# A graph kernel: edge rows gathered in input order into one table, and the sort placed between the operations of the dense rounds

### What does this kernel compute?

```python
h = x @ node_W.T + node_b + (drone_feat @ drone_W.T + drone_b)[batch]
for W, a_s, a_d, cb, g, lb in layers:                 # two layers
    xh = (h @ W.T).reshape(N, H, C)
    alpha_s = jnp.sum(xh * a_src[None], axis=-1)
    alpha_d = jnp.sum(xh * a_dst[None], axis=-1)
    e = jax.nn.leaky_relu(alpha_s[src] + alpha_d[dst], NEG_SLOPE)
    m = jax.ops.segment_max(e, dst, num_segments=N)
    ex = jnp.exp(e - m[dst])
    s = jax.ops.segment_sum(ex, dst, num_segments=N)
    alpha = ex / (s[dst] + 1e-16)
    out = jax.ops.segment_sum(xh[src] * alpha[:, :, None], dst, num_segments=N)
    h = h + jax.nn.relu(layer_norm(jnp.mean(out, axis=1) + b, g, lb))
x = _layernorm(x + h @ out_W.T + out_b, axis=-1)
# then four message steps (bond matrices, segment sum, GRU), and a last layer norm
```

### Which lines change?

Three things are rearranged.

- GpSimd starts when the keys are loaded. It gathers the x rows of both ends of the edges in input order (392 indirect DMAs) into rows of 65 words, whose last word is `src`. Each block of 28 places is written to a DRAM table `edge_x`. After the sort, one gather of 196 indirect DMAs takes whole rows in sorted order. The gather of `src` and the two sorted gathers from `x` are gone. The exchange of the lists through DRAM stands in the queue before the last block of the 392.
- The sort no longer stands ahead of the dense rounds. It is a generator whose operations DVE issues between the operations of the first 32 rounds; the 14 transposes are issued by PE in rounds 9 to 22, into PSUM bank 2. These rounds are unrolled (33 instead of 9). The last decoding steps wait for round 30.
- In the logits of layer 0 ACT copies the two halves of each block's rows into `stage`, where SP issued a DMA before. `flags(1)`, which needs the payload, moves from ahead of the scan of layer 0 to ahead of the logits of layer 1, and the scan's steps lie in `stage` there. Some buffers move between `r1`, `r2` and `r3`.

```diff
--- before.py
+++ after.py
@@ -36,10 +36,12 @@
 EB = T // BT
 QB = BT // 4
 PAY = 2 + BONDF
+XROW = 2 * XF + 1
...
 GRU0, DSTB = 19, -(-T * XF // 512)
+TURN0, TURNS, DECODE, AHEAD = 9, 14, 30, 32
...
         edge_tab = dram("edge_tab", (EP, PAY), F32)
+        edge_x = dram("edge_x", (EP, XROW), F32)
         sort_s = dram("sort_s", (EP, PAY), F32)
...
+        r1 = sb("r1", T * XROW)
...
@@ -324,56 +328,30 @@
         lay_i = lay_i.bitcast(I32)
         lay_g, lay_h = (r3[:, 4096 + i * 512:4608 + i * 512].bitcast(I32) for i in range(2))
         odd = r3[:, 5120:5121]
-        s_turn, s_turned, s_dv = sem("s_turn"), sem("s_turned"), sem("s_dv")
+        s_turn, s_turned, s_read, s_dv = sem("s_turn"), sem("s_turned"), sem("s_read"), sem("s_dv")
+        rows_x = r1[:].rearrange("p (t c) -> p t c", c=XROW)
         n_dv = [0]
-        turns = [0]
-
-        def chain_dv(dve, ins):
+
+        def sorted_so_far(dve):
+            dve.wait_ge(s_dv, n_dv[0])
+
+        def counted(ins):
             ins.then_inc(s_dv, 1)
             n_dv[0] += 1
-
-        def sort_start(dve):
+
+        def edge_lists(dve):
 
             v = nc.vector
-            keyf, mag = lay_f[:, 0:2 * T], lay_g[:, 0:2 * T]
-            edge_i, gray, bit = lay_h[:, 0:T], lay_i[:, 0:P], lay_i[:, P:P + 7 * P // 7]
             dve.wait_ge(ld_keys, 32)
+            v.tensor_copy(rows_x[:, :, 2 * XF].bitcast(I32), src_t)
...
+            v.tensor_copy(pay_si[:, :, 1], dst_t).then_inc(pay_ready, 1)
...
+                sorted_so_far(dve)
                 v.tensor_tensor(olo, lo, hi, ALU.min)
-                chain_dv(dve, v.tensor_tensor(ohi, lo, hi, ALU.max))
+                yield
+                counted(v.tensor_tensor(ohi, lo, hi, ALU.max))
                 cur[0] = 1 - cur[0]
-
-            def turn(sign):
-
...
-                dve.sem_inc(s_turn, 1)
-                turns[0] += 1
-                dve.wait_ge(s_turned, turns[0])
...
+            def turned(n, sign):
+
                 o = pair[1 - cur[0]].rearrange("p (g c) -> p g c", g=4)
-                i = ps[:, turns[0] % 2, :].rearrange("p (g c) -> p g c", g=4)
+                i = ps[:, 2, :].rearrange("p (g c) -> p g c", g=4)
+                dve.wait_ge(s_turned, n + 1)
                 if sign is None:
-                    chain_dv(dve, v.tensor_copy(o, i))
+                    m = v.tensor_copy(o, i)
                 else:
-                    chain_dv(dve, v.tensor_tensor(o, i, sign.unsqueeze(1).broadcast_to([P, 4, P]), ALU.mult))
+                    m = v.tensor_tensor(o, i, sign.unsqueeze(1).broadcast_to([P, 4, P]), ALU.mult)
+                m.then_inc(s_read, 1)
+                dve.wait_ge(s_read, n + 1)
...
             for kk in range(1, 9):
                 for width in [1 << j for j in range(kk, 0, -1)]:
-                    exchange(width, width == 1 << kk)
-            for kk in range(1, 8):
-                turn(turn_sign[:, kk - 1, :])
-                for width in [1 << j for j in range(kk, 0, -1)]:
-                    exchange(width, False)
-                turn(None)
-                for width in [1 << j for j in range(8, 0, -1)]:
-                    exchange(width, False)
+                    yield from exchange(width, width == 1 << kk)
+            for n in range(TURNS):
+                sorted_so_far(dve)
+                dve.sem_inc(s_turn, 1)
+                yield "turn"
+                turned(n, turn_sign[:, n // 2, :] if n % 2 == 0 else None)
+                yield
+                for width in [1 << j for j in range(n // 2 + 1 if n % 2 == 0 else 8, 0, -1)]:
+                    yield from exchange(width, False)
             assert cur[0] == SORTED
+            sorted_so_far(dve)
             dve.sem_inc(lists_sorted, 1)
-            dve.sem_inc(s_turn, 1)
-
-            dve.wait_ge(ld_lists, 32)
+            yield "lists"
...
+            v.tensor_copy(idx_s, idx[:, 1, 1:T + 1]).then_inc(lists_read, 1)
...
-        def sort_pe(pe):
-            tr = nc.tensor.transpose
-            cur, moves = 1, sum(range(1, 9))
-            for n in range(14):
-                cur = (cur + moves) % 2
-                pe.wait_ge(s_turn, n + 1)
-                for g in range(4):
-                    if n % 2 == 0:
-                        t = tr(ps[:, (n + 1) % 2, g * P:(g + 1) * P], pair[cur][:, g * P:(g + 1) * P], ident)
-                    else:
-                        t = tr(ps[:, (n + 1) % 2, g * P:(g + 1) * P], pair[cur][:, g * P:(g + 1) * P], ident)
-                t.then_inc(s_turned, 1)
-                moves = 1 + (n // 2 + 1 if n % 2 == 0 else 8)
-            pe.wait_ge(s_turn, 15)
+        def sort_turn(pe, n):
+
+
+            cur = (1 + sum(range(1, 9)) + sum(1 + (i // 2 + 1 if i % 2 == 0 else 8) for i in range(n))) % 2
+            pe.wait_ge(s_turn, n + 1)
+            for g in range(4):
+                t = nc.tensor.transpose(ps[:, 2, g * P:(g + 1) * P], pair[cur][:, g * P:(g + 1) * P], ident)
+            t.then_inc(s_turned, 1)
...
+            def turn(self):
+                n = self.round - TURN0 if self.known else -1
+                return n if 0 <= n < TURNS else None
+
             def has(self, d):
                 return not self.known or 0 <= self.block(d) < DB
 
@@ -520,13 +580,13 @@
 
         def dense_rounds(eng, body):
 
-            looped = (DB - 11) // 4
-            for i in range(-1, 8):
+            looped = (DB - AHEAD - 3) // 4
+            for i in range(-1, AHEAD):
                 body(At(0, i))
             with eng.Fori(0, looped) as v_:
                 for c in range(4):
-                    body(At(v_ + 2, c))
-            for i in range(4 * looped + 8, DB + 4):
+                    body(At(v_ + AHEAD // 4, c))
+            for i in range(4 * looped + AHEAD, DB + 4):
                 body(At(0, i))
 
...
@@ -576,6 +636,9 @@
                     after(pe, n_xt, at_, 0)
                     after(pe, n_t5e, at_, -4)
                     split(6, (wt[:, W_H0A:W_H0A + P], wt[:, W_H0B:W_H0B + P]), xt_b[at_.ring(0, 4)], n_hm)
+                if at_.turn() is not None:
+                    after(pe, n_f3, at_, -3)
+                    sort_turn(pe, at_.turn())
                 if at_.has(-1):
                     after(pe, n_s2, at_, -1)
                     after(pe, n_l3, at_, -3)
@@ -583,6 +646,8 @@
                 if at_.has(-2):
                     after(pe, n_h1, at_, -2)
                     after(pe, n_f3, at_, -3)
+                    if at_.turn() is not None:
+                        pe.wait_ge(s_read, at_.turn() + 1)
                     split(2, dv[:, D_WC[1]:D_WC[1] + P], h1b[at_.ring(-2, 2)], n_z3)
...
+            sorting = sort_dve(dve)
+            stop = [None]
+
+            def sort_some(n):
+
+
+                while n > 0 and stop[0] is None:
+                    stop[0] = next(sorting, "end")
+                    n -= 1
+
             def body(at_):
+                decode = at_.known and at_.round >= DECODE
                 if at_.has(-4):
                     after(dve, n_t5, at_, -4)
                     if at_.has(-6):
                         dve.wait_ge(n_sx[at_.ring(-4, 2)], 32 * at_.half(-4))
                     v.tensor_copy(x1o[at_.ring(-4, 2)], ps[:, 6, :]).then_inc(n_t5e, 1)
+                if decode and stop[0] == "lists":
+                    stop[0] = None
+                if at_.known:
+                    sort_some(20 if at_.turn() is not None else 2)
                 if at_.has(-3):
                     scaled(at_, -3, two(2), dcol(D_BC[1]), wide(rs3), n_r3, n_f3)
                     shifted(at_, -3, 1, rs3, n_f3, n_a3)
+                if at_.turn() is not None:
+                    assert stop[0] == "turn"
+                    stop[0] = None
+                    sort_some(1)
+                if at_.has(-3):
                     after(dve, n_x1, at_, -4)
                     added(at_, -3, rs3, h1b[at_.ring(-3, 2)], h2b, n_a3, n_h2)
+                if at_.known:
+                    sort_some(6)
                 if at_.has(-1):
                     scaled(at_, -1, two(0), dcol(D_BC[0]), wide(rs2), n_r2, n_f2)
                     shifted(at_, -1, 0, rs2, n_f2, n_a2)
+                if at_.known:
+                    sort_some(2)
                 if at_.has(-2):
                     after(dve, n_t1, at_, -2)
                     if at_.has(-4):
@@ -705,8 +794,11 @@
                     added(at_, -1, rs2, hb[at_.ring(-1, 2)], h1b[at_.ring(-1, 2)], n_a2, n_h1)
                 if at_.has(-3):
                     scaled(at_, -3, ps[:, 6, :], dcol(D_OBC), rs4, n_r4, n_f4)
+                if at_.known:
+                    sort_some(5 if at_.turn() is not None and at_.turn() % 2 else 3)
 
             dense_rounds(dve, body)
+            assert stop[0] == "end"
...
-                def load(b, slot):
-                    sp.dma_start(stg[slot].rearrange("p (d c) -> p d c", d=2),
-                                 r1[:].rearrange("p (d c) -> p d c", d=2)[:, :, bass.ds(b * SB, SB)])\
```

(210 more changed lines are left out.)

75 lines of the change are left out of this document (23 added, 52 removed).

### What did one profiled run look like?

The page is one execution under the profiler, slowest core; times in us unless marked ns, Lnnn a source line. Parts: engine busy times, 40 slices in busy tenths (PEclk is TensorE's granted clock), DMA queues, the critical chain, the costliest instruction groups (busy, mean ns, idle before and its releaser), DMA issues.

```text
span 4862.4 us, 40621 instructions
## 1 busy us (share of the span) xinstructions
PE 3598.8 (74%) x11204; PEld 1889.9 (39%) x11204; DVE 3356.9 (69%) x4040; ACT 1761.6 (36%) x2740; POOL 3164.9 (65%) x3159
## 2 busy tenths in 40 slices
PE   2599999766288762775788888797887898788650
PEld 2244444456143362442343333333443444344330
DVE  6666666318577704997487787698799699789740
ACT  0366666324266610003566666212211311311230
POOL 0477777777377777722777777773774776477276
PEclk9999999758699955557899999898999999899875
DMA  2122333230131152101211111301651452254000
GB/s 61 35 87 96 104 99 107 94 128 6 57 113 59 42 180 87 61 31 56 69 44 46 39 32 30 52 1 34 36 35 42 31 39 36 38 39 37 35 13 12
DMA packets 215437, 272.82 MB, mean 56 GB/s; under 512 B 92932, under 2 KB 148196, under 8 KB 212724
## 3 DMA queue, kind: packets, MB, share of 16 engines
q1 hardware_dynamic: 113700, 218.31, 13.3%
q0 software_dynamic: 101584, 52.75, 12.5%
HBM read 105.87 MB, written 132.84 MB: 49 GB/s over the span
## 4 chain that ended last, share of the span: by engine, by line
POOL 32%; DVE 25%; issue 20%; PE 13%; ACT 6%; DMA 2%; DVEq 1%; ACTq 0%; SPq 0%; POOLq 0%
POOL r L2601 15%; DVE r L1883 6%; POOL nst L2575 4%; POOL h_tab L2583 4%; PE ps L1856 4%; POOL small L2575 4%; POOL out L2583 4%; DVE r L1301 2%; DVE r L1787 2%; DVE r L1764 2%; DVE r L1182 2%; ACT r L1717 1%; ACT r L1700 1%; DVE r L1760 1%; DVE r L385 1%
## 5 line engine op out<-in xcount | busy, mean ns | idle before, releaser
L2601 POOL DMA_INDIRECT r<-agg_tab,small x588 | 570.6, 970 | 362.5 <-issue 192.1
L1856 PE MATMUL ps<-l,stage 128*128 128x512 f32 x1176 | 539.6, 602 | 19.5 <-DVE alpha L1875 19.5
L2575 POOL DMA_INDIRECT r<-x_tab,small x392 | 398.4, 1016 | 129.3 <-issue 127.9
L2601 POOL DMA_INDIRECT r<-x_in,small x392 | 396.7, 1012 | 126.8 <-issue 124.6
L1638 PE MATMUL ps<-r,wt 128*128 128x512 f32 x496 | 281.4, 650 | 140.7 <-ACT r L1709 139.1
L2583 POOL DMA_INDIRECT x_tab<-r,small x196 | 202.5, 1033 | 220.6 <-ACTq L1458 158.8
L1856 PEld LDWEIGHTS ps<-l,stage 128*128 128x128 f32 x1176 | 213.8, 192 | 244.1 <-issue 214.2
L1760 DVE TENSOR_TENSOR r<-r 128x512 f32<-128x512 f32 x248 | 172.0, 694 | 188.5 <-ACT r L1700 187.6
L2583 POOL DMA_INDIRECT h_tab<-r,small x196 | 209.5, 1069 | 132.5 <-ACTq L1451 70.4
L1717 ACT ACTIVATE r<-r,wt 128x512 f32<-128x512 f32 x248 | 179.0, 722 | 310.1 <-DVE r L1787 310.1
L1652 PE MATMUL ps<-r,wt 128*128 128x512 f32 x496 | 275.5, 639 | 21.3 <-DVE r L1770 21.3
(11 more groups left out here) (386 smaller groups left out, 8702.6 us busy)
## 6 DMA issues: line engine op xcount, KB each, us to landing
h_tab<-r SPq DMA_DIRECT2D x49, 512.0 KB, 3.7
r<-x_in SPq DMA_DIRECT2D x49, 256.0 KB, 2.9
x_tab<-stage SPq DMA_DIRECT2D x49, 256.0 KB, 3.7
x1d_tab<-stage SPq DMA_DIRECT2D x49, 256.0 KB, 4.0
stage<-r SPq DMA_DIRECT2D x14, 896.0 KB, 4.8
r<-x1d_tab SPq DMA_DIRECT2D x49, 256.0 KB, 2.6
ht_dram<-r SPq DMA_DIRECT2D x7, 1792.0 KB, 7.7
r<-ht_dram SPq DMA_DIRECT2D x7, 1792.0 KB, 7.5
```

The source lines that it names most:

```text
L1856: t = mm(ps[:, 3 + 2 * r + j, :], lhs, uw4[:, 2 * r + j, :], start=True, stop=True)
L2575: nc.gpsimd.indirect_dma_start(rows(t), None, table, bass.IndirectOffsetOnAxis(ap=index(t), axis=0)).then_inc(done, 16)
L2601: nc.gpsimd.indirect_dma_start(rows(t), None, table, bass.IndirectOffsetOnAxis(ap=index(t), axis=0)).then_inc((got_even, got_odd)[t // BT ...
```

### What were the times without the change?

| | before |
|---|---|
| median of 3 runs | 4883.27 us (4882.46 to 4884.81) |
| profiled execution: its own time | 4864.22 us |
| profiled execution: span | 4862.4 us |
| PE busy | 3598.8 us (74%) |
| DVE busy | 3356.9 us (69%) |
| POOL (GpSimd) busy | 3164.9 us (65%) |
| ACT busy | 1761.6 us (36%) |
| mean granted clock of TensorE | 0.863 |

### What was predicted before the run?

PE's dense phase was to set the gain: starting 134 us earlier, values at 1083 us plus 46 of stretch and 10 of extras put the scan near 1140 instead of 1266, saving 126 us: 4758 us, range 4715 to 4820.

### Faster or slower?

New time over old: 0.9655, so faster.

| | before | after |
|---|---|---|
| median | 4882.86 us (4877.14 to 4884.81, 4 runs) | 4711.36 us (4709.70 to 4720.68, 4 runs) |
| ratio | | 0.9655 (95% interval 0.9638 to 0.9671) |
| profiled execution: its own time | 4864.22 us | 4711.47 us |
| granted clock of TensorE | 0.863 | 0.864 |

The kernel became 171.5 us faster by the medians. The forecast was faster, at 4758 us, and the time lies 3.6 us under the low end of its range (4715).

A forecast was written before the change was run, and what follows sets the result against it.

The forecast's parts named there:

- what bounds each stretch: Ahead of the first scan: DVE almost alone in the sort, PE (96% busy) in dense rounds, then the GpSimd queue.
- the gain would be set by the dense phase: Layer 0: with the queue off the path, values end at 1083 us plus whatever the dense rounds stretch.
- the queue's early start: GpSimd: 392 gathers start at about 15 us, sorted rows there at about 810, payload near 1080, so off the path.
- the stretch of the dense rounds: Dense rounds with the sort inside them: 46 us longer, 26 from turn rounds plus 20 for handovers.
- broken handovers: Dense rounds: handovers between engines disturbed by the sort's operations, estimated at 20 us more.
- term of 26 us: 14 turn rounds: 16.2 us of DVE against about 14 a round, transposes adding some 1.1 us to PE.
- the sum by single rounds: Turn rounds: 8.8 us on DVE plus 16 x 0.42 + 0.7 = 7.4 us for eight exchanges, making 16.2.
- its slower way: About 30 sorting rounds: each loses 6 us as PE waits on DVE, PE's clock halves; about 4950 us, slower 0.04.
- The scan was forecast at 1140 us: First scan of layer 0: begins near 1140 instead of 1266 us, 126 us saved.
- The end of the values before: Layer 0 in the kernel before: values end at 1217 us, the base for 1217 - 134 = 1083 us.
- 10 us set aside between the values and the scan: Between layer 0's values and scan: 10 us for flags, barrier and ACT's extra copy.

### Why was the prediction right about the direction and wrong about the size?

**The main cause.** The kernel became 171.5 us faster (4882.9 to 4711.4) because two serial pieces ahead of the first segment scan went away, 164.5 us in the traces. The sort no longer holds back the dense rounds: their first transpose comes at 45 us instead of 171, and they stretch by only 11 us (749.7 to 760.7), so the values of layer 0 end 114 us earlier. And the scan no longer waits on the GpSimd queue for the payload: 48.4 us of wait and the flags behind it are gone, 50 us. With the sort put back in front and the new gathers and the later flags kept, the kernel took 4812.1 us against 4868.3 for the kernel before on the same chip, and its scan started 49 us earlier: that is the queue's part, with the flags. The remaining 115 us of the scan's shift are the hidden sort's. With the flags alone put back ahead of the scan, the scan started 11.5 us later, so some 39 of the 50 us are the earlier payload.

**Right: what bounds each stretch.** The prediction named DVE alone during the sort, PE in the dense rounds, and the queue at the end of the values. All three showed. It also said that the gain would be set by the dense phase once 196 gathers were gone from the queue. In the trace after the payload's last gathers are issued at 1098 us (it had said near 1080), and the scan starts at 1102 without waiting for them.

**Not in the prediction: the hidden sort needs the new queue.** The prediction took the queue's early start as a way to take it off the path. With the hidden sort but the old order of gathers, which needs the sorted lists first, the kernel took 5050.4 us, 182 us slower than before. The sort is finished later when it is spread over rounds: the 784 gathers of the old queue began only at 422 us, the last of the payload was issued at 1513, and the scatter behind it started at 1517 instead of 1323. Gathering in input order gives the queue 392 DMAs that need no sort, and that makes a late sort affordable. The reverse does not hold: the new queue with the sort in front gained 56 us by itself.

**Wrong: the stretch of the dense rounds.** This is the step that failed. The prediction put the stretch at 46 us: 26 from rounds in which PE has the sort's transposes and DVE can have more work than a round is long, and 20 estimated for broken handovers between engines. It measured 11.0 us, so 35 us of the forecast's miss lie here. PE's own 56 transposes account for 8.8 us of it. Here is their line in the groups on PE, 20 to 800 us:

```profile
L505 PE MATMUL ps<-kc,r 128*128 128x128 f32 x56 | 8.8, 280 | 3.2 <-DVE r L736 3.2
```

The prediction had these transposes at 1.1 us a round, 15 us in 14 rounds. Its term of 26 us comes to 23 when its own parts are added up again (14 times 1.1, and 1.1 more in the seven rounds with eight exchanges). The rest of the 46, some 30 us, was to be time in which PE waits for DVE: 20 for handovers, the others because a round with eight exchanges would need 16.2 us of DVE. In the 14 rounds with transposes, 182.9 to 399.0 us, PE waited for DVE 8.9 us in all; in 14 rounds of the kernel before it waited 6.0. That is 2.9 us more, and with the 8.8 it makes up the 11.7 us by which these 14 rounds are longer than 14 rounds without the sort (216.1 against 204.4, which is 14.6 us a round, not 14).

So the failed step is the sum by single rounds, with the handovers on top. It put all 16 operations of eight exchanges into one round. The kernel puts at most 13 of them there, in the gaps behind the turn (6, 2 and 5 in the diff), and the other three at the start of the next round, which has fewer of its own. The starts of neighbouring rounds then lie 16.0 and 15.0 us apart in turn, about 31 us for two, with DVE busy 90% over both. DVE's surplus of one round was done in the next and hardly reached PE.

The 20 us for broken handovers were not a wrong fear, but they did not apply to four short gaps. With the same operations in one stretch ahead of the round's first LayerNorm operation, the dense rounds grew by another 72 us and the kernel took 4767.8 us. With every exchange done twice in the four gaps, 101 us more of DVE's work, they grew by 78 us and it took 4774.2 us. In both, about 50 us are longer waits of PE and 23 us its own matmuls at a lower granted clock (0.96 over the dense rounds against 0.99). The prediction had named this as its slower way, PE waiting for DVE with the clock falling, and had priced it far higher. So the first 101 us of exchanges came with 11 us of stretch and the next 101 us with 78: the change fills the room and stops about where it ends.

**Smaller misses.** The scan was forecast at 1140 us and started at 1101.6. Of the 38 us, 35 are the stretch. The dense rounds start 126 us earlier, not 134, since a load of `x` that used to pass under the sort is now waited for (8 us the other way). The end of the values before was taken as 1217 us from coarse windows, and DVE's timeline has 1210 (7 us). Of 10 us set aside between the values and the scan, some 6 were used (4 us).

**Wrong: the range.** Its low end was 4715 us. The 38 us at the scan alone would have left the time just inside it: 4882.9 less the scan's 164.5 is 4718. What put it outside are the 7 us between the scan's 164.5 and the medians' 171.5, and these are not explained. What followed the scan moved with it, as forecast, up to the four message steps. In them the profiled execution of the kernel after lost some 11 us, and that of the kernel before was 18.6 us under its median. So the mis-sized stretch is 35 of the 47 us between forecast and time. The last few, which decide between just inside and just outside the range, stay open, so that the range was missed and not just met tells little about the argument.

### What carries over to other kernels?

Before hiding a serial stage under a busy one, ask what else waits for its result. Here the sort could only be hidden after the queue had been given work that needs no sorted list; hiding it with the old queue cost 182 us. Operations of an engine with room were nearly free beside a bound engine in short gaps between the operations that the bound engine waits for: the same work in one stretch cost 72 us, and twice the work in the same gaps 78. And the room of such an engine is better counted over neighbouring rounds than in each: here the work that one round was too short for was done in the next.

### What did the runs show of the hardware?

GpSimd's indirect DMAs took longer while DVE ran operations that read two tensors in SBUF. In the kernel with the old queue the payload gathers fell beside the segment scans. GpSimd's timeline:

```profile
1377.87 0.95 POOL L2658 DMA_INDIRECT nst<-edge_tab,small  x1 [0.30 <-issue]
1379.12 7.26 POOL L2658 DMA_INDIRECT nst<-edge_tab,small  x1 [0.30 <-issue]
1386.68 6.28 POOL L2658 DMA_INDIRECT nst<-edge_tab,small  x1 [0.30 <-issue]
1393.26 6.28 POOL L2658 DMA_INDIRECT nst<-edge_tab,small  x1 [0.30 <-issue]
1399.84 6.28 POOL L2658 DMA_INDIRECT nst<-edge_tab,small  x1 [0.30 <-issue]
1406.42 0.94 POOL L2658 DMA_INDIRECT nst<-edge_tab,small  x1 [0.30 <-issue]
```

and DVE's:

```profile
1378.93 26.44 DVE L1385 TENSOR_TENSOR_SCAN r<-stage,r 128x3136 f32<-128x3136 f32 x4 [3.98 <-SPq L170]
```

While the four scans of 6.67 us each run, an indirect DMA takes 6.28 to 7.26 us on GpSimd, one for each scan, and 0.95 us before and after. The same in the kernel after, in groups on GpSimd, from 830 to 950 us, where DVE is nearly idle:

```profile
L2660 POOL DMA_INDIRECT nst<-edge_tab,small x97 | 91.6, 944 | 29.5 <-issue 29.5
```

and from 1010 to 1095 us, beside the values' products and sums of 1.22 us:

```profile
L2660 POOL DMA_INDIRECT nst<-edge_tab,small x48 | 72.2, 1504 | 14.6 <-issue 14.6
```

The mean rises from 944 to 1504 ns. The Trainium skill, page "SBUF — State Buffer", section "SBUF: two separate sides", describes one pair of ports that VectorE and GpSimd share under an exclusive lock. A VectorE operation with two SBUF inputs takes it only against a GpSimd operation that reads SBUF, and the loser is blocked for the whole instruction. The traces agree: each scan reads two SBUF tensors, the indirect DMA takes its 128 offsets from SBUF, and beside each scan stands one indirect DMA of 6.28 us, the first of 7.26. No run here tells that lock from another reason for the same pattern. The sort's own exchanges, 0.42 us each and also with two SBUF inputs, cost the queue little: the 392 gathers of `x` rows, most of them beside the sort, took 1039 ns in the mean and 1075 ns with every exchange done twice, against 1012 ns for the 392 of `x` rows before.
